# Last layer's preparation block: a third weight buffer, router columns in the low-rank product, side work between the expert products

### What is the reference?

```python
logits = xf @ gate_w.T                      # 2048 x 256 by 256 x 32
scores = jax.nn.softmax(logits, axis=-1)
tw, ti = jax.lax.top_k(scores, 4)
tw = tw / (tw.sum(-1, keepdims=True) + 1e-20)
we = zeros.at[arange(T)[:, None], ti].add(tw)
rg, ru = xf @ Rg.T, xf @ Ru.T               # low-rank inputs, 128 wide each
...
# each of 32 experts, weighted by we[:, e] and summed
g = jax.nn.silu(rg @ Ug_e.T @ Cg_e.T)       # 176 wide
u = ru @ Uu_e.T @ Cu_e.T
y += w_e[:, None] * (((g * u) @ Rd.T) @ Ud_e.T @ Cd_e.T)
...
# shared expert, 352 wide
g = jax.nn.silu(xf @ s_Rg.T @ s_Ug.T @ s_Cg.T)
u = xf @ s_Ru.T @ s_Uu.T @ s_Cu.T
sh = g * u @ s_Rd.T @ s_Ud.T @ s_Cd.T
return y + sh
```

### What was edited?

A third set of buffers for expert weights is added (`W_BUFS`); the two small parts of it lie in unused partitions of `low.out_b`, and the transfers of a pair go from nine to eight. The router's 32 columns join `low.down`, so that one product of 288 columns gives low-rank inputs and logits, a tile at a time, into one of two PSUM banks (`side_ps`). All that is not an expert's product (token transposes, low-rank product, shared expert) takes these two banks in the order of the list `SIDE`, between the experts' products; the first expert comes ahead of the first token transpose. Ranking follows expert 7 and placing follows expert 8; before they stood after expert 2 and within expert 3. VectorE's last steps of the routing run in parts on a smaller buffer. The diff, cut:

```diff
+RX = 2 * R1 + E1
...
-        self.down = sb("l_down", [P, KC, 2 * R1])
-        self.gate_w = sb("l_gate_w", [P, KC, E1])
+        self.down = sb("l_down", [P, KC, RX])
         self.up = sb("l_up", [P, E1, 2 * I1])
         self.out_a = sb("l_out_a", [P, E1, D])
-        self.out_b = sb("l_out_b", [I1B, E1, D])
+        self.out_b = sb("l_out_b", [P, E1, D])
...
+W_BUFS = 3
+SIDE = [("turn", 0), ("turn", 1), ("down", 0), ("gate", 0), ("turn", 2), ("turn", 3), *[("reduce", tile) for tile in range(4)],
+        *[("turn", j) for j in range(4, 8)], *[("reduce", tile) for tile in range(4, 16)],
+        ("s_turn", 0), ("s_turn", 1), ("s_up", 0), ("s_up", 1), ("s_p", 0),
+        *[("s_in", k) for k in range(4)], ("s_out", 0), ("s_out", 1)]
+RANK_AFTER = ("s_p", 0)
...
-        hit = late_out[:, 0:K1 * 512]
-        before = late_out[:, 0:TILES1 * E1].rearrange("p (r e) -> p r e", e=E1)
+        hit = mid_up[:, 0:1024]
+        before = mid_up[:, 0:1024].rearrange("p (r e) -> p r e", e=E1)
...
-        H = range(2)
+        H = range(W_BUFS)
...
-        cgb, cub = pairs("cgb", I1B, P), pairs("cub", I1B, P)
+        spare = low.out_b[HALF:HALF + I1B, :, :].rearrange("p e k -> p (e k)")
+        cgb, cub = ([spare[:, (2 * h + n) * 2 * P:(2 * h + n + 1) * 2 * P].rearrange("p (g k) -> p g k", g=2) for h in H]
+                    for n in range(2))
...
+        side_ps = bank[0:2]
+        c_ps, t_ps = bank[0], bank[1]
...
+                def load(n):
+                    h = n % W_BUFS
+                    if n >= W_BUFS:
+                        sp.wait_ge(o_made, 2 * (n - W_BUFS) + 2)
+                    e = slice(2 * n, 2 * n + 2)
+                    for a, b, name in ((cga, cgb, "Cg"), (cua, cub, "Cu")):
+                        sp.dma_start(a[h][:, :, :], f(name)[e, 0:P, :].rearrange("e p k -> p e k")).then_inc(in_ready[h], 16)
+                        sp.dma_start(b[h][:, :, :], f(name)[e, P:I1, :].rearrange("e p k -> p e k")).then_inc(in_ready[h], 16)
+                    sp.dma_start(ud[h][:, :, :], f("Ud")[e].rearrange("e p k -> p e k")).then_inc(in_ready[h], 16)
+                    sp.dma_start(cd[h][:, :, :, :].rearrange("p e c k -> p (e c) k"),
+                                 f("Cd")[e].rearrange("e (c p) k -> p (e c) k", p=P)).then_inc(in_ready[h], 16)
+                    for dst, name in ((ug, "Ug"), (uu, "Uu")):
+                        sp.dma_start(dst[h][:, :, :], f(name)[e].rearrange("e p k -> p e k")).then_inc(in_ready[h], 16)
+
+                load(0)
+                sp.dma_start(Rd[:, :], f("Rd")).then_inc(rd_in, 16)
+                sp.dma_start(rg[0], f("Rg")).then_inc(down_in, 16)
+                sp.dma_start(rg[1], f("Ru")).then_inc(down_in, 16)
+                sp.dma_start(gw, f("gate_w")).then_inc(down_in, 16)
+                sp.dma_start(s_u[2], f("s_Ud")).then_inc(down_in, 16)
+                sp.dma_start(s_cd, f("s_Cd").rearrange("(c p) k -> p c k", p=P)).then_inc(down_in, 16)
+                load(1)
...
-                for n in range(E1 // 2):
-                    h = n % 2
-                    if n >= 2:
-                        sp.wait_ge(o_made, 2 * n - 2)
...
+                for n in range(2, E1 // 2):
+                    load(n)
...
+                def side(name):
+                    k = SIDE.index(name)
+                    if k >= 2:
+                        pe.wait_ge(side_kept, k - 1)
+                    return side_ps[k % 2]
...
+                def reduce_x(tile):
+                    out = side(("reduce", tile))
+                    pe.wait_ge(side_kept, SIDE.index(("gate", 0)) + 1)
+                    pe.wait_ge(side_kept, SIDE.index(("turn", tile // 2)) + 1)
+                    for c in range(KC):
+                        mm = pe.matmul(out[:, 0:RX], core.xT[:, c, tile * P:(tile + 1) * P], low.down[:, c, :],
+                                       start=(c == 0), stop=(c == KC - 1))
+                    mm.then_inc(side_made, 1)
...
-                    h, g, b = e // 2 % 2, e % 2, e % 2
-                    pe.wait_ge(in_ready[h], 144 * (e // 4 + 1))
-                    if e < 2:
-                        pe.wait_ge(s_made, 7)
-                    else:
+                    h, g, b = e // 2 % W_BUFS, e % 2, e % 2
+                    pe.wait_ge(in_ready[h], 16 * 8 * (e // 2 // W_BUFS + 1))
+                    if e >= 2:
                         pe.wait_ge(p_kept, e - 1)
...
-                        mm = pe.transpose(ct_ps[b][:, m * I1 + P:(m + 1) * I1], y[h][:, g, :], core.ident[0:I1B, 0:I1B])
+                        mm = pe.transpose(ct_ps[b][:, m * I1 + P:(m + 1) * I1], y[h][:, g, :], core.ident[HALF:HALF + I1B, HALF:HALF + I1B])
...
-                def reduce_x(j):
-                    if j >= 1:
-                        pe.wait_ge(xr_ready, j)
-                    for k in range(2):
-                        tile = 2 * j + k
-                        for c in range(KC):
-                            mm = pe.matmul(r_ps[:, k * 256:k * 256 + 256], core.xT[:, c, tile * P:(tile + 1) * P],
-                                           low.down[:, c, :], start=(c == 0), stop=(c == KC - 1))
-                    mm.then_inc(xr_ps, 1)
+                def expert(e):
+                    expert_up(e)
+                    if e + 1 < E1:
+                        expert_turn(e + 1)
+                    expert_out(e)
 
                 def rank():
                     pe.wait_ge(sel_ready, 1)
-                    pe.wait_ge(xr_ready, 2)
+                    pe.wait_ge(side_kept, SIDE.index(RANK_AFTER) + 1)
...
+                expert_turn(0)
+                pe.wait_ge(rd_in, 16)
+                expert(0)
                 turn(0)
                 turn(1)
-                shared_turn()
+                down_turn()
+                gate_turn()
+                expert(1)
                 turn(2)
                 turn(3)
-                shared_up()
-                turn(4)
-                turn(5)
-                shared_out()
-                turn(6)
-                turn(7)
-                expert_turn(0)
-                pe.wait_ge(xt_stored, 8)
-                for tile in range(NT):
-                    for c in range(KC):
-                        mm = pe.matmul(l_ps[:, tile * E1:(tile + 1) * E1], core.xT[:, c, tile * P:(tile + 1) * P],
-                                       low.gate_w[:, c, :], start=(c == 0), stop=(c == KC - 1))
-                mm.then_inc(logits, 1)
-                pe.wait_ge(rd_in, 16)
-                for e in range(E1):
-                    expert_up(e)
-                    if e + 1 < E1:
-                        expert_turn(e + 1)
-                    if e == 3:
-                        place()
-                    if e in (0, 1):
-                        reduce_x(e)
-                    expert_out(e)
-                    if e == 2:
-                        rank()
-                    if 4 <= e < 10:
-                        if e == 4:
-                            pe.wait_ge(slot_kept, 2)
-                        reduce_x(e - 2)
+                for tile in range(4):
+                    reduce_x(tile)
+                expert(2)
+                for j in range(4, 8):
+                    turn(j)
+                for tile in range(4, 8):
+                    reduce_x(tile)
+                expert(3)
+                for tile in range(8, 16):
+                    reduce_x(tile)
+                expert(4)
+                shared_turn(0)
+                shared_turn(1)
+                expert(5)
+                shared_up(0)
+                shared_up(1)
+                expert(6)
+                shared_p()
+                expert(7)
+                rank()
+                expert(8)
+                place()
+                expert(9)
+                pe.wait_ge(slot_kept, 2)
+                for e in range(10, 14):
+                    shared_in((e - 10) // 2, (e - 10) % 2)
+                    expert(e)
+                for e in range(14, 16):
+                    shared_out(e - 14)
+                    expert(e)
+                for e in range(16, E1):
+                    expert(e)
...
+                def keep_xr(tile):
+                    act.activation(xr[:, tile, :], side(("reduce", tile))[:, 0:RX], ACT.Copy).then_inc(side_kept, 1)
...
+                keep_turned(0)
+                keep_expert(0)
                 store(0)
                 store(1)
-                act.wait_ge(s_turned, 1)
-                for n in range(2):
-                    act.activation(s_ct[n][:, :], s_ps[1 + n][:, 0:SI], ACT.Copy).then_inc(s_kept, 1)
-                act.activation(s_udt[:, :], s_ps[3][:, P:2 * P], ACT.Copy).then_inc(s_kept, 1)
-                act.activation(low.down[:, :, :], s_ps[0][:, :].rearrange("p (c n) -> p c n", c=KC), ACT.Copy).then_inc(s_kept, 1)
-                act.activation(low.gate_w[:, :, :], s_ps[3][:, 0:KC * E1].rearrange("p (c n) -> p c n", c=KC),
-                               ACT.Copy).then_inc(s_kept, 1)
```

(190 more changed lines are left out.)

60 lines of the change are left out of this document (10 added, 50 removed).

### What does the profiler show before the change?

How to read it: one execution, slowest core, us unless ns; L and a number is a source line. 1 busy time by engine, 2 the same in 40 slices (tenths; PEclk the granted TensorE clock), 3 DMA queues, 4 the chain that set the end, 5 groups by cost and what they waited for, 6 DMA issues and landing times. The chain is left out here.

```text
span 3691.0 us, 51880 instructions
## 1 busy us (share of the span) xinstructions
PE 2806.0 (76%) x15998; PEld 1897.2 (51%) x16000; DVE 1680.4 (46%) x4078; ACT 1164.2 (32%) x2903; POOL 846.7 (23%) x1074
## 2 busy tenths in 40 slices
PE   5376886424953597979979798897979978889976
PEld 3132333313632465657566565765657666555544
DVE  3495003573335255464644646455464653202226
ACT  3002662100001233433434343333433433443321
POOL 1300000162037031231403214031231400700016
PEclk9577996555555588989989898998989987889998
DMA  3960000002648110010001101011010001522223
GB/s 102 129 177 5 0 0 26 16 11 66 153 103 81 16 61 13 29 40 30 12 13 35 35 29 23 1 46 24 30 23 23 13 13 50 180 89 89 91 83 91
DMA packets 270173, 189.15 MB, mean 51 GB/s; under 512 B 124115, under 2 KB 241635, under 8 KB 270017
## 3 DMA queue, kind: packets, MB, share of 16 engines
q1 hardware_dynamic: 251396, 148.90, 15.4%
q0 software_dynamic: 15360, 31.94, 4.7%
q10 hardware_dynamic: 3264, 6.29, 1.5%
HBM read 127.56 MB, written 69.54 MB: 53 GB/s over the span
## 5 line engine op out<-in xcount | busy, mean ns | idle before, releaser
L1543 PE MATMUL h_pair<-xT,h_w 128*128 128x512 f32 x768 | 359.5, 620 | 12.4 <-DMA h_w<-in_L_attn_Wqkv 12.4
L2009 DVE SCALAR_TENSOR_TENSOR h_kq<-h_pair,l_taps,h_kq 128x1021 f32<-128x1021 f32 (+2 forms) x192 | 245.2, 1280 | 102.3 <-ACT h_kq L1779 97.8
L1993 POOL TENSOR_TENSOR h_temp<-h_temp,h_rms 128x512 f32<-128x512 f32 x64 | 66.5, 1039 | 884.8 <-ACT h_rms L1861 848.0
L1543 PEld LDWEIGHTS h_pair<-xT,h_w 128*128 128x128 f32 x768 | 152.2, 200 | 189.5 <-issue 184.0
L1570 PEld LDWEIGHTS h_pair<-ones,h_temp 128*128 128x128 f32 x1024 | 152.7, 238 | 28.5 <-ACT h_temp L1798 23.8
L1570 PE MATMUL h_pair<-ones,h_temp 128*128 128x1 f32 x1024 | 151.0, 282 | 17.2 <-ACT h_temp L1798 17.2
L1554 PE MATMUL h_pair<-h_w,xT 128*128 128x512 f32 x256 | 132.0, 664 | 16.1 <-DVE h_temp L2009 16.1
L481 PE MATMUL a_sc<-a_qs,a_ks 99*128 x384 | 104.2, 343 | 44.2 <-ACT x_tok L533 18.0
L1692 PE MATMUL h_pair<-h_wo,h_temp 128*128 128x256 f32 x512 | 129.4, 396 | 11.0 <-ACT h_temp L1868 11.0
L1577 PE MATMUL h_pair<-h_kq 128*128 128x256 f32 x512 | 135.9, 428 | 0.0
L2009 DVE SCALAR_TENSOR_TENSOR h_temp<-h_pair,l_taps,h_temp 128x1021 f32<-128x1021 f32 (+2 forms) x96 | 121.5, 1280 | 27.8 <-ACT h_temp L1779 25.6
(11 more groups left out here) (457 smaller groups left out, 6578.1 us busy)
## 6 DMA issues: line engine op xcount, KB each, us to landing
h_de<-l_into SPq DMA_DIRECT2D x8, 2048.0 KB, 7.5
m_x<-a_zero SPq DMA_DIRECT2D x1, 12288.0 KB
x_xg<-m_x SPq DMA_DIRECT2D x96, 128.0 KB, 2.2
m_y<-x_yo SPq DMA_DIRECT2D x96, 128.0 KB, 1.7
qk_parts<-a_parts SPq DMA_DIRECT2D x16, 384.0 KB, 3.7
a_qs<-qk_parts SPq DMA_DIRECT2D x12, 512.0 KB, 58.8
a_ks<-qk_parts ACTq DMA_DIRECT2D x12, 512.0 KB, 59.1
e_wg<-in_L_ffn_w_gate SPq DMA_DIRECT2D x16, 384.0 KB, 3.7
```

Of the source, the lines that this page charges most:

```text
L1543: mm = pe.matmul(to[:, a:a + 512], h_.w[:, ty, c, h * DK:(h + 1) * DK], core.xT[:, c, b * T + a:b * T + a + 512], start=(c == 0), stop=(c ...
L1993: pool.tensor_tensor(h_.og, h_.og, spread(h_.rms[:, :], [P, QH, P]), ALU.mult).then_inc(og_ready, 1)
L2009: step = v.scalar_tensor_tensor(out=to[:, d:T], in0=h_.pair[n][:, 0:T - d], scalar=tap(r, ty, h, k), in1=to[:, d:T], op0=ALU.mult, op1=ALU ...
```

### How long did it take before?

| | |
|---|---|
| median of three runs | 3698.45 us (3695.02 to 3703.16) |
| profiled execution | 3692.74 us, its span 3691.0 us |
| mean granted TensorE clock | 0.811 |
| busy over the span | PE 76%, PEld 51%, DVE 46%, ACT 31%, POOL 23% |
| DMA | 189.15 MB, mean 51 GB/s |

### Did it help?

The edit saved 1.1% of the run time.

The changed kernel takes 3655.97 us (3652.07 to 3664.07, four runs) against 3697.11 us before: a ratio of 0.9887, interval 0.9867 to 0.9906, some 41 us less. The profiled execution's span is 3656.1 us against 3691.0 us.

The account below looks back on a forecast made before the run. TensorE was taken to set the pace in the preparation block: 11 us (columns), 14 us (third buffer) and 4 us (head) sum to 29 us, less some 4 us for the scatter's end, leaving 25: 3673 us, range 3660 to 3690.

Parts of the forecast that it names:

- the price of the waits for weights: Ahead of the expert turns: a third buffer shrinks TensorE's idle 20.3 us, ended by weight transfers; 14 us counted as gain.
- The discount for shared DMA engines: At the expert turns: only 14 of 20.3 us idle counted, since scatter and weights still share the DMA engines.
- An expert's time: In the preparation block: 17 matmuls per expert, 46 fitting in 10 us at full clock, so 3.7 us each.
- the side work: Before the scatter: turns, low-rank product and half-clock head, together with nine experts, put placing near 3163 to 3168 us.
- the scatter's start was put too late: After placing, which now follows expert 8: the scatter starts near 3172 us, where it had started at 3143.8 us.
- The stall that it feared on the two banks: Side work waiting on ScalarE pushes placing beyond 3200 us, scatter ends at 3290, kernel takes 3706 us; slower given 0.04.
- 11 for the columns: Router matmuls, 13.5 us at clock 0.50, become 32 columns of the low-rank product, costing 2.2 us: 11 us net.
- 4 for the head: At the block's head, TensorE idle for half of 3080 to 3090 us: an expert's work there gives about 4 us.
- That the scatter would end last: At the block's end: scatter ends near 3259 us, about with the experts or some us behind, taking some 4 us off.

### Why the prediction missed, and the cause of the gain

The forecast was a gain of 25 us, to 3673 us, with a range from 3660 to 3690. Measured were 3656 us, a gain of 41 us. The direction was right, the size too small, and the time lies below the range. Below, the block is the preparation stage of the last mixture of experts, from its first instruction of the norm to the next stage's first load, and its experts end where ScalarE's last copy of an expert's product starts.

**The main cause: the third weight buffer, 37 of the block's 41.6 us when it is put in alone, and nearly half of that is clock.** Put alone into the kernel before, it shortened the block from 206.4 to 169.5 us and the kernel to 3664 us. From about the scatter's start to the block's end the same 510 matmuls were done in 103.5 us instead of 140.4 us: TensorE was idle 20.2 us less and busy 16.7 us less, and its granted clock was 1.00 instead of 0.88. Taken out of the changed kernel, the third buffer cost 27.5 us of the block.

**The step that failed: the price of the waits for weights.** The prediction's term for the third buffer was 14 us; it measured 36.9 us. It took TensorE as busy in almost all of each slice, and the twelve waits, 20.3 us in all, at less than their length, as if the clock ran on through them.

```profile
PE m_bank L2338 <- DMA w_cd_h<-in_L_ffn_Cd: 20.3, 12, 3.9
```

The profile before showed otherwise: from 3180 to 3190 us TensorE was busy for 6.85 us of ten, and behind 3190 us slices had clocks of 0.52, 0.66, 0.72 and 0.83. A matmul of 128 x 256 in an expert's last product takes 0.38 us at the shortest and 0.66 us at the longest of the 64; with the third buffer alone the longest is 0.42 us. That the gap lowers the clock, and not the transfer that it waits for, was shown by stalls made on ScalarE: 22.6 us of them, in eight pieces of 2.8 us, added 23.5 us to the busy time of the same 383 matmuls, and the clock stood at 0.83 and 0.81 even where no transfer moved. The Trainium skill, page "TensorE: Matmul & The Clock Gate", section "HAM oscillation — how this bites in real kernels", describes such a kernel, which waits for a transfer at every tile and starts each tile at the low clock; the trace agrees in part. Here 16.7 us of clock went with 20.2 us of idle time, but not every wait was followed by the low clock: TensorE waited 0.47 us before 3170.14 us and 1.42 us before 3180.12 us, and the slices behind both stood at 1.00; it waited 3.06 us before 3190.03 us, and the slice behind stood at 0.52.

**The discount for shared DMA engines was wrong too.** The prediction kept 6 us of the waits because scatter and weights share the DMA engines. With three buffers no wait between experts was left, at a higher DMA share beside the scatter (up to 0.87) than before (up to 0.64), so bandwidth was not what made the waits. What is left is the time to issue and land, as in this refill of the kernel before:

```profile
3182.60 0.37 SPq L2281 DMA_DIRECT2D w_ug_h<-in_L_ffn_Ug  x1
...
3186.21 0.98 SPq L2286 DMA_DIRECT2D w_cd_h<-in_L_ffn_Cd  x2
...
3190.03 0.33 PE L2338 MATMUL m_bank<-ident,w_cga_h 128*128 128x128 f32 x1 [3.06 <-DMA w_cd_h<-in_L_ffn_Cd]
```

The nine transfers of a pair are issued from 3182.60 to 3187.19 us, and TensorE goes on 7.4 us after the first issue. Its own work from that issue on lasted only 4.4 us, as the transposes of the next pair's weights begin ahead of the last product of the pair in between; the wait of 3.06 us is the difference. The waits also went on after the scatter had ended, 6.0 us from 3236 us on.

**An expert's time was too long, and the side work too.** 3.7 us were read from a slice with 46 matmuls, in which TensorE was busy for 9.07 of 10 us; full slices hold 53, so it is 3.2 to 3.3 us. For nine experts that is 4 us of the 20 us by which the scatter's start was put too late (3172 us); the rest lies in what was allowed for the head, the token transposes and the low-rank product together. The scatter started 8 us later than before, counted from the block's start, at 3152 us on the old time line, and its last instruction ended 156.8 us after the block's start, or at 3234 us, where the prediction had its end at 3259 us. The stall that it feared on the two banks did not come: until the scatter's start, TensorE waited 0.8 us in all for ScalarE's copies of the transposed tokens.

**What held as a sum, by luck.** The rest of the change (router columns, head, order) was put at 15 us of TensorE's time: 11 for the columns and 4 for the head. With the third buffer alone the experts ended 167.8 us after the block's start, with all of the change 151.6 us: 16.2 us. But the parts are off both ways. The columns are 5.6 us of it, measured by taking them apart again; they stand at the high clock now, and 13.5 us was their price at the low one. The other 10.6 us are head, order and the smaller parts of the change together; which of them was not tried. Some of it may be clock: up to the scatter's start the mean clock was 0.88 after the change and 0.71 before.

**That the scatter would end last was right, its price was not.** TensorE's experts end 53.1 us earlier than before (36.9 and 16.2), the block 41.6 us. The 11.4 us between are the scatter: with half of its transfers left out, the block ended 1.4 us after ScalarE's last copy, as before the change, and 11.4 us earlier. The prediction gave it 4 us. That is near the 4.9 us by which the last scatter instruction outlasts the last copy; what it left out is that the next stage's first load comes 8.0 us after that instruction, and not 1.4 us. So with the third buffer in place, order and columns bring 16 us on TensorE and 4.7 us to the block; with two buffers they brought 14.1 us to the block.

### What carries over to other kernels?

A short wait of TensorE in a dense stretch can cost its length and the slow matmuls behind it (here 20.2 and 16.7 us): compare busy time and clock of the same matmuls with a stretch that has no waits, before pricing the wait. A double buffer that is refilled only when a whole group is done is too short as soon as issue and landing together are longer than the work between the refill's start and the next use (here 7.4 against 4.4 us); count both. When work in front of a long scatter is reordered, put the scatter's start ahead of everything that can wait, since after the gain it may be what ends the stage.

### What was not expected of the hardware?

Behind the last indirect transfer the block's end comes late. The DMA view of the kernel after from 3240 to 3250 us, in 40 slices of 0.25 us, GB/s:

```profile
GB/s 197 0 0 0 279 246 0 0 0 0 0 0 0 0 0 0 0 0 0 0 0 0 0 0 0 0 0 0 0 0 0 0 0 0 0 0 0 0 119 279
```

The last scatter instruction ended at 3240.5 us. The last bytes of the scatter move at about 3241.5 us and the next stage's first load is issued at 3248.5 us; in between nothing is moved for 7 us. With the columns apart the gap was the same (the last scatter instruction ended at 3250.1 us and the first load came at 3258.1 us, 8.0 us again). Where the scatter ended well before the experts, the next load followed the last copy by 1.4 us. What the 7 us are spent on no run here shows.
